# Tail of a graph-and-experts kernel by tiles of 128 rows with a PSUM bank each and new orders, and the adj_lo products of x2 behind the other eight of a group

## The chip, the cores and the metric

One Trainium2 chip, all 8 cores. Each core computes 512 of the 4096 output rows from its own block of the adjacency matrix; the cores don't exchange anything. The metric is the time on the device, in microseconds (us), of the slowest core. Engines: TensorE (PE; PEld is its weight load), VectorE (DVE), ScalarE (ACT), GpSimd (POOL), SyncE (SP), which issues all DMAs here.

## What is computed

x and x2 are 4096 x 128, adj is 4096 x 4096, all float32.

```python
def conv(x, a, eps, W, b):                  # 3 layers, 128 x 128
    ax = a @ x
    h = ax + (1.0 + eps[0]) * ax
    for i in range(3):
        h = relu(h @ W[i].T + b[i])
    return h

def gnn(x1, x2, adj):
    merged = concatenate((conv(x1, adj, eps1, W1, b1), conv(x2, adj, eps2, W2, b2)), axis=1)
    return merged @ Wm.T + bm

def ffn(x):                                 # 4 experts, the best 2 kept
    gates = softmax(x @ gW + gb)
    topv, topi = top_k(gates, 2);  topw = softmax(topv)
    return shared_mlp(x) + sum(topw * experts(x)[topi])

x = x + gnn(layernorm(x), x2, adj)
x = x + ffn(layernorm(x))
```

## The kernel before

**Loaded stage.** A core holds its 4096 x 512 part of adj transposed, as 16 chunks of two node blocks; two chunks are a group, so there are groups 0 to 7, and x and x2 come in groups of the same rows. Group 0 is multiplied in float32 (L738). From group 1 on every operand is split in a high part of reduced precision and the rest: ScalarE makes adj_hi (L395) and z_hi of the normalised x (L401, L407), VectorE makes adj_lo (L488), z_lo of x (L535), z_hi of x2 (L512) and the layer-norm statistics, GpSimd makes the power that gives 1/std (L340) and z_lo of x2 (L345). A product is then three matmuls of 512 columns into one PSUM bank, agg[1] for x2 and agg[0] for x: high x high (L742), high x low of z (L746), low of adj x high (L750). A group is 12 of them for x2, for each of the four node blocks high, low_z, low_adj, and then 12 for x. The last group (7) is done in halves of 256 columns.

**Tail.** The core's 512 rows are two halves of 256 (halves 0 and 1, two tiles of 128 rows each). Every step of the tail is one instruction, or few, for a half: the last group's products (`last_half`, and for half 1 `last_chunks` 0 to 3 for x and 4 to 7 for x2), the scaled sum (`input`), three convolution layers for x (ScalarE's relus) and for x2 (VectorE's) as `conv` k with k = 2 x layer + branch, `merge`, x1 = merge + x + bias, its layer norm (`moments`, `aggregate`, GpSimd's `rstd`, `normalise`), the transposes and the split of the normalised rows (`features`), the gate's `logits` and its softmax and choice (small VectorE operations of 8 to 32 columns and two `exp` on ScalarE), eight products `mlp` 0 to 7 (first layers of the shared network and four experts, the shared second layer 5, the experts' second layers 6 and 7), `rows` and `spread`, which bring the gate weights to the layout of the hidden values, `pair`, which multiplies by them, `out`, the addition of x1 and one store for each half.

**Order.** Each engine works through its own queue in order; waits are on semaphores. In the tail four tables (TENSOR_TAIL, SCALAR_TAIL, VECTOR_TAIL, GPSIMD_TAIL) of (half, step, number) set each engine's order, and `take` issues them. SP issues the loads first and, at the end, waits for each half's result to store it. GpSimd has behind the groups x_bias, then first_lo (L360, the low part of the first layers' weights, which waits for ScalarE's first_hi, L421), then its table: the powers of the two halves and the bias rows (`brow`, five small operations, L367 to L381).

**PSUM.** There are eight banks. HALF_BANKS gives each half four, named W, X, Y, Z, and a step writes its half's 256 columns in one of them: the convolutions in X and Y, merge in Z, the products mlp 0 to 7 in X, Z, Y, W, X, Z, Y, Z. Since mlp 7 stands in the bank of mlp 5, it waits for six relus (`needed`).

## Time and profile before

| | us |
|---|---|
| median of 3 runs | 84.56 (84.3 to 84.92) |
| the profiled execution, slowest core | 84.27 |
| its span on that core (core 2) | 82.5 |
| spans of all cores | 81.1 to 82.5, granted clock 0.998 to 1.0 |
| PE busy | 74.3 (90%), 367 matmuls |
| DVE busy | 52.5 (64%) |
| ACT busy | 45.2 (55%) |
| POOL busy | 26.7 (32%) |

The page's slices of the span, a digit for the busy tenths of each of 40 slices (2.06 us each):

```
PE   4992499989999999999999999999988997899970
DVE  1333027399499999989999953532477479656250
ACT  6004000794979797987979790046322558496400
POOL 4040015408409366390845705101706035000000
PEclk9999999999999999999999999999999999999999
DMA  0899999999999999999999961000000000000011
```

PEclk is the granted clock in tenths of full speed. The DMA line shows the loaded stage, which ends in slice 24; behind it lies the tail. The times in views below are counted from the span's start on the core that is named (core 2 if none is). A matmul's record covers its way to its last result, so records of matmuls that follow one another overlap, and the time that one holds the engine is the distance of two starts.

### The profile page before, as it was taken

How to read it: one execution, taken by the hardware profiler on the slowest of the kernel's cores; microseconds unless marked ns; L12 is line 12 of the kernel's file. 1: busy time of each engine (PE TensorE's matmuls, PEld its weight loads, DVE VectorE, ACT ScalarE, POOL GpSimd, SP SyncE). 2: the span in 40 equal slices, each digit the busy share in tenths (PEclk: the TensorE clock that was granted, in tenths of full speed). 3: DMA queues.
4: the chain of work that ended last, by engine and by line, in shares of the span. 5: the costliest groups of instructions: out<-in, count | busy, mean ns of one | idle time of the engine just before them, and what ended most of it. 6: DMA issues, size and time to landing. Idle time of an engine off the chain costs nothing.

```text
span 82.5 us, 1202 instructions; the slowest of 8 cores (81.1 to 82.5 us)
## 1 busy us (share of the span) xinstructions
PE 74.3 (90%) x367; PEld 54.4 (66%) x367; DVE 52.5 (64%) x189; ACT 45.2 (55%) x87; POOL 26.7 (32%) x33
## 2 busy tenths in 40 slices
PE   4992499989999999999999999999988997899970
PEld 1340244457867888888888889997863793866760
DVE  1333027399499999989999953532477479656250
ACT  6004000794979797987979790046322558496400
POOL 4040015408409366390845705101706035000000
PEclk9999999999999999999999999999999999999999
DMA  0899999999999999999999961000000000000011
GB/s 20 252 161 240 313 316 340 337 329 326 359 298 321 321 346 350 327 333 295 318 235 316 314 213 45 8 0 0 0 0 0 0 0 0 4 8 0 0 64 64
DMA packets 5602, 14.78 MB, mean 179 GB/s; under 512 B 1230, under 2 KB 1884, under 8 KB 4828
## 3 DMA queue, kind: packets, MB, share of 16 engines
q1 hardware_dynamic: 5596, 14.71, 57.0%
q8 instruction: 3, 0.05, 0.2%
q14 instruction: 3, 0.02, 0.1%
HBM read 14.45 MB, written 0.26 MB: 178 GB/s over the span
## 4 chain that ended last, share of the span: by engine, by line
PE 62%; DMA 17%; SPq 7%; DVE 5%; ACT 3%; issue 2%; ACTq 0%
DMA adj_raw<-in_adj_dram 17%; PE banks L750 14%; PE banks L742 13%; PE banks L746 13%; PE banks L833 6%; PE banks L936 4%; SPq L291 3%; PE banks L900 3%; PE banks L848 3%; SPq L288 2%; SPq L285 2%; ACT work L429 2%; DVE adj_lo L488 1%; PE banks L864 1%; ACT adj_hi L395 1%
## 5 line engine op out<-in xcount | busy, mean ns | idle before, releaser
L742 PE MATMUL banks<-adj_hi,z_hi 128*128 128x512 f32 (+1 forms) x64 | 24.3, 382 | 0.0
L750 PE MATMUL banks<-adj_lo,z_hi 128*128 128x512 f32 (+1 forms) x64 | 23.3, 367 | 0.4 <-DVE adj_lo L488 0.4
L746 PE MATMUL banks<-adj_hi,z_lo 128*128 128x512 f32 (+1 forms) x64 | 19.8, 363 | 0.0
L395 ACT ACTIVATE adj_hi<-adj_raw 128x1024 fp32r<-128x1024 f32 x14 | 14.1, 1051 | 9.5 <-DMA adj_raw<-in_adj_dram 9.4
L488 DVE TENSOR_TENSOR adj_lo<-adj_raw,adj_hi 128x1024 fp32r<-128x1024 f32 x14 | 17.0, 1219 | 3.1 <-ACT adj_hi L395 3.1
L401 ACT ACTIVATE z_raw<-z_raw,shift,rstd 128x128 f32<-128x128 f32 x30 | 12.4, 484 | 7.0 <-DVE shift L530 6.9
L345 POOL TENSOR_TENSOR z_lo<-z_raw,z_hi 128x512 fp32r<-128x512 f32 x7 | 9.0, 1290 | 20.5 <-DVE z_hi L512 20.5
L340 POOL TENSOR_TENSOR rstd<-var,mhalf 128x4 f32<-128x4 f32 (+1 forms) x10 | 11.7, 1169 | 12.1 <-DVE var L524 12.1
L429 ACT ACTIVATE work<-banks,bcol 128x256 f32<-128x256 f32 x22 | 9.6, 472 | 8.5 <-PE banks L833 5.2
L750 PEld LDWEIGHTS banks<-adj_lo,z_hi 128*128 128x128 f32 x64 | 12.1, 188 | 3.1 <-DVE adj_lo L488 1.3
L742 PEld LDWEIGHTS banks<-adj_hi,z_hi 128*128 128x128 f32 x64 | 12.1, 188 | 2.8 <-ACT z_hi L407 0.5
L746 PEld LDWEIGHTS banks<-adj_hi,z_lo 128*128 128x128 f32 x64 | 11.9, 189 | 2.1
L738 PE MATMUL banks<-adj_raw,z_raw 128*128 128x512 f32 x16 | 7.1, 597 | 2.5 <-DMA adj_raw<-in_adj_dram 2.5
L493 DVE BATCH_NORM_STATS2 stats<-z_raw 128x6 f32<-128x128 f32 x32 | 6.9, 278 | 3.0 <-DMA z_raw<-in_x_dram 3.0
L833 PE MATMUL banks<-work,w_plain 128*128 128x256 f32 x28 | 8.2, 396 | 0.5 <-ACT work L429 0.3
L738 PEld LDWEIGHTS banks<-adj_raw,z_raw 128*128 128x128 f32 x16 | 3.0, 190 | 6.3 <-issue 6.3
L755 PE MATMUL banks<-idle 128*128 128x512 bf16 x17 | 5.5, 499 | 1.2 <-DVE idle L545 1.2
L512 DVE CAST z_hi<-z_raw 128x512 fp32r<-128x512 f32 x7 | 2.9, 420 | 4.7 <-DMA z_raw<-in_x_dram 4.7
L833 PEld LDWEIGHTS banks<-work,w_plain 128*128 128x128 f32 x28 | 4.3, 189 | 2.1 <-issue 1.8
L535 DVE TENSOR_TENSOR z_lo<-z_raw,z_hi 128x512 fp32r<-128x512 f32 x7 | 4.8, 685 | 1.2 <-ACT z_hi L407 1.2
L590 DVE TENSOR_SCALAR work<-banks,bcol 128x256 f32<-128x256 f32 x6 | 2.9, 481 | 3.2 <-PE banks L833 3.2
L755 PEld LDWEIGHTS banks<-idle 128*128 128x128 bf16 x17 | 2.0, 123 | 4.3 <-issue 2.2
(84 smaller groups left out, 80.3 us busy)
## 6 DMA issues: line engine op xcount, KB each, us to landing
adj_raw<-in_adj_dram SPq DMA_DIRECT2D x5, 1024.0 KB, 19.4
z_raw<-in_x_dram SPq DMA_DIRECT2D x16, 256.0 KB, 15.7
adj_raw<-in_adj_dram SPq DMA_DIRECT2D x6, 512.0 KB, 11.4
w_plain<-in_weights_dram SPq DMA_DIRECT2D x1, 1152.0 KB, 18.3
x_bias<-in_own_x_dram SPq DMA_DIRECT2D x1, 256.0 KB, 17.8
out_dram<-y SPq DMA_DIRECT2D x2, 128.0 KB, 1.7
cst<-in_consts_dram SPq DMA_DIRECT2D x1, 201.0 KB, 17.4
w_exp<-in_w_exp_dram SPq DMA_DIRECT2D x1, 128.0 KB, 15.0
```

The lines of the kernel that those rows point to most:

```text
L340: nc.gpsimd.tensor_tensor(rstd[:, slot, ts], var[:, slot, ts], mhalf[:, ts], ALU.pow).then_inc(rstd_sem, 1)
L345: nc.gpsimd.tensor_tensor(z_lo[:, 1, node_group(g), :], x2_slot(g), z_hi[:, 1, node_group(g), :].bitcast(F32), ALU.subtract).then_inc(x2_l ...
L395: nc.scalar.activation(adj_hi[:, (c - NATIVE) % SPLIT_RING], adj_raw[:, c], ACT.Copy).then_inc(adj_hi_ready, 1)
L401: last = nc.scalar.activation(z_raw[:, 0, T * g + t, :], z_raw[:, 0, T * g + t, :], ACT.Identity, scale=rstd[:, g, t:t + 1], bias=shift[:, ...
L429: return nc.scalar.activation(dst, src, ACT.Relu, bias=bcol[:, bias_col:bias_col + 1])
L488: nc.vector.tensor_tensor(adj_lo[:, c], adj_raw[:, c], adj_hi[:, (c - NATIVE) % SPLIT_RING].bitcast(F32), ALU.subtract).then_inc(adj_lo_re ...
L738: return nc.tensor.matmul(agg[v], z_raw[:, v, CW * c + k, :], by_rows(adj_raw[:, c], k), start=c == 0 and k == 0, stop=False)
L742: return nc.tensor.matmul(dst, z_hi[:, v, CW * c + k, :], by_rows(adj_hi[:, (c - NATIVE) % SPLIT_RING], k)[:, cols], start=start, stop=False)
L746: return nc.tensor.matmul(dst, z_lo[:, v, CW * c + k, :], by_rows(adj_hi[:, (c - NATIVE) % SPLIT_RING], k)[:, cols], start=False, stop=stop)
L750: return nc.tensor.matmul(dst, z_hi[:, v, CW * c + k, :], by_rows(adj_lo[:, c], k)[:, cols], start=False, stop=stop)
L755: nc.tensor.matmul(banks[:, 7, :], idle[:, 0:P], idle[:], start=True, stop=True)
L833: return nc.tensor.matmul(dst, wtile(w_plain, k), rhs, start=start, stop=stop)
```

## The change

In the groups 1 to 6 the four `low_adj` products of x2 stand behind all eight `high` and `low_z` of the group, where they stood behind their own pair. In the tail the sums, convolutions, merge, x1, layer norm, features, the last product of `out`, the last addition and the stores are done for tiles of 128 rows, each tile in a bank of its own (two banks for each branch). `conv` k is now k = 4 x layer + 2 x branch + tile. `last_half` 0 is cut into `last_high` and `last_low`. The sums signal `summed`, the relus `conv_in`. Half 0's bank W is bank 6 and half 1's Z is bank 0; mlp 7 moves to bank W and waits for 5 relus in place of 6; `spread` moves from W, X to Z, X. first_hi is made in two parts. All four tables are new.

```diff
-        HALF_BANKS = ((0, 5, 3, 2), (1, 4, 7, 6))
+        HALF_BANKS = ((6, 5, 3, 2), (1, 4, 7, 0))
...
-        CONV_BANK, MERGE_BANK, FEATURES_BANK, GATE_BANK = "XY", "Z", "Y", "W"
-        MLP_BANK, ROWS_BANK, SPREAD_BANK, OUT_BANK = "XZYWXZYZ", "X", "WX", "ZY"
+        CONV_BANK, MERGE_BANK, FEATURES_BANK, GATE_BANK, LAST_BANK = ("ZX", "WY"), "ZX", "WY", "W", "XY"
+        MLP_BANK, ROWS_BANK, SPREAD_BANK, OUT_BANK = "XZYWXZYW", "X", "ZX", "WY"
+
+        def ps_tile(which, part, i):
+            return banks[:, HALF_BANKS[part.half]["WXYZ".index(which)], tile_cols(part.tiles[i])]
...
             for part in halves:
-                sp.wait_ge(out_ready[part.half], 1)
-                sp.dma_start(out_rows[:, part.ts, :], by_tile(y[:, part.cols])).then_inc(stored, 16)
-            sp.wait_ge(stored, 32)
+                for i, t in enumerate(part.tiles):
+                    sp.wait_ge(out_ready[part.half], i + 1)
+                    sp.dma_start(out_rows[:, t, :], y[:, tile_cols(t)]).then_inc(stored, 16)
+            sp.wait_ge(stored, 16 * T)
...
 GPSIMD_TAIL = (
-    (0, "rstd", 0), (0, "brow", 0), (1, "rstd", 0), (0, "brow", 1),
+    (0, "brow", 0), (0, "brow", 1), (0, "rstd", 0), (0, "rstd", 1), (1, "rstd", 0), (1, "rstd", 1),
 )
...
+            def conv(part, k):
+                layer, i = k // 4, k % 2
+                dve.wait_ge(bias_cols_landed, 16)
+                dve.wait_ge(conv_mm[1][part.half], 2 * layer + i + 1)
+                nc.vector.tensor_scalar(work[:, BRANCH[1], tile_cols(part.tiles[i])], ps_tile(CONV_BANK[1][i], part, i),
+                                        bcol[:, LAYERS + layer:LAYERS + layer + 1], 0.0, ALU.add, ALU.max
+                                        ).then_inc(conv_in[1][part.half], 1)
...
                     low_z(agg[1], c, 1, k, everything)
+                for c, k in nodes:
                     if k == 0:
                         pe.wait_ge(adj_lo_ready, ready(c))
                     low_adj(agg[1], c, 1, k, everything)
...
             def conv(part, k):
-                layer, v = k // 2, k % 2
-                pe.wait_ge(weights_landed, 16)
-                pe.wait_ge(conv_in[v][part.half], layer + 1)
-                plain(ps(CONV_BANK[v], part), LAYERS * v + layer, work[:, BRANCH[v], part.cols]
+                layer, v, i = k // 4, k // 2 % 2, k % 2
+                if part.half == 0 and layer == 0:
+                    pe.wait_ge(weights_landed, 16)
+                if layer == 0:
+                    pe.wait_ge(summed[v][part.half], i + 1)
+                else:
+                    pe.wait_ge(conv_in[v][part.half], 2 * (layer - 1) + i + 1)
+                plain(ps_tile(CONV_BANK[v][i], part, i), LAYERS * v + layer, work[:, BRANCH[v], tile_cols(part.tiles[i])]
                       ).then_inc(conv_mm[v][part.half], 1)
...
-                needed = {4: 1, 5: 2, 6: 3, 7: 6}
+                needed = {4: 1, 5: 2, 6: 3, 7: 5}
...
-                    pe.wait_ge(gated[part.half], k)
-                for i, t in enumerate(part.tiles):
+                    pe.wait_ge(gated[part.half], min(k, 2))
+                for i in (k - 2,) if k >= 2 else range(HALF_T):
```

How the orders move, at three places. First TensorE around the convolutions of half 0, before (L833 is a convolution, L742, L746 and L750 one node block of `last_chunks`, 128x256 a product of 256 columns):

```order
L746 MATMUL banks<-adj_hi,z_lo 128x256 [waits z_lo_ready]
L746 MATMUL banks<-adj_hi,z_lo 128x256 x3
L833 MATMUL banks<-work,w_plain 128x256 [waits conv1_in_half0,weights_landed]
L742 MATMUL banks<-adj_hi,z_hi 128x256 [waits z_lo_ready,adj_lo_ready]
L746 MATMUL banks<-adj_hi,z_lo 128x256
L750 MATMUL banks<-adj_lo,z_hi 128x256
L833 MATMUL banks<-work,w_plain 128x256 [waits conv0_in_half0,weights_landed]
L833 MATMUL banks<-work,w_plain 128x256 [waits conv1_in_half0,weights_landed]
L742 MATMUL banks<-adj_hi,z_hi 128x256 [waits z_lo_ready,adj_lo_ready]
L746 MATMUL banks<-adj_hi,z_lo 128x256
L750 MATMUL banks<-adj_lo,z_hi 128x256
L833 MATMUL banks<-work,w_plain 128x256 [waits conv0_in_half0,weights_landed]
```

and after (L852 is a convolution, L757, L761 and L765 a node block; summed and conv_in are the signals of the sums and the relus):

```order
L761 MATMUL banks<-adj_hi,z_lo 128x256 x3
L852 MATMUL banks<-work,w_plain 128x128 [waits summed1_half0,weights_landed] x2
L757 MATMUL banks<-adj_hi,z_hi 128x256 [waits z_lo_ready,adj_lo_ready]
L761 MATMUL banks<-adj_hi,z_lo 128x256
L765 MATMUL banks<-adj_lo,z_hi 128x256
L852 MATMUL banks<-work,w_plain 128x128 [waits summed0_half0,weights_landed]
L852 MATMUL banks<-work,w_plain 128x128 [waits conv1_in_half0] x2
L852 MATMUL banks<-work,w_plain 128x128 [waits summed0_half0,weights_landed]
L757 MATMUL banks<-adj_hi,z_hi 128x256 [waits z_lo_ready,adj_lo_ready]
L761 MATMUL banks<-adj_hi,z_lo 128x256
L765 MATMUL banks<-adj_lo,z_hi 128x256
L852 MATMUL banks<-work,w_plain 128x128 [waits conv0_in_half0]
```

Each convolution of 256 columns is now two of 128, with its own waits, and the chunks between them stand elsewhere: before the first of these rows the order of before has half 1's four x2 chunks, which now stand behind half 0's convolutions.

Second, GpSimd and VectorE at half 0's layer norm. GpSimd's queue from the first layers' weights to its end, before (L360 first_lo, L340 the power of a half, L367 to L381 the bias rows):

```order
L360 TENSOR_TENSOR first_lo<-w_plain,first_hi 128x768 [waits first_hi_ready]
L340 TENSOR_TENSOR rstd<-var,mhalf 128x2 [waits half_var_half0]
L367 CAST brow_hi<-brow 14x128 [waits brow_landed]
L369 TENSOR_TENSOR brow_lo<-brow,brow_hi 14x128 [waits brow_step]
L340 TENSOR_TENSOR rstd<-var,mhalf 128x2 [waits half_var_half1]
L374 TENSOR_TENSOR brow_part<-brow_hi,cst 14x128 [waits brow_step,consts_landed]
L377 TENSOR_TENSOR brow_lo<-brow_lo,cst 14x128
L381 TENSOR_TENSOR brow_ext<-brow_part,brow_lo 14x128 [waits brow_step]
```

and after (L375, L355 and L382 to L396):

```order
L375 TENSOR_TENSOR first_lo<-w_plain,first_hi 128x768 [waits first_hi_ready]
L382 CAST brow_hi<-brow 14x128 [waits brow_landed]
L384 TENSOR_TENSOR brow_lo<-brow,brow_hi 14x128 [waits brow_step]
L389 TENSOR_TENSOR brow_part<-brow_hi,cst 14x128 [waits brow_step,consts_landed]
L392 TENSOR_TENSOR brow_lo<-brow_lo,cst 14x128
L396 TENSOR_TENSOR brow_ext<-brow_part,brow_lo 14x128 [waits brow_step]
L355 TENSOR_TENSOR rstd<-var,mhalf 128x1 [waits half_var_half0] x2
L355 TENSOR_TENSOR rstd<-var,mhalf 128x1 [waits half_var_half1] x2
```

All five operations on the bias rows now stand ahead of the first power, and the powers are four of one column. VectorE in the same place, before (L575 the sum of half 1's x, L590 relus, L598 x1, L493 to L524 the statistics, L505 normalise):

```order
L590 TENSOR_SCALAR work<-banks,bcol 128x256 [waits conv1_mm_half0,bias_cols_landed] x3
L575 SCALAR_TENSOR_TENSOR work<-banks,scale,work 128x256 [waits partial_x_ready,agg0_done_half1,scale_ready]
L590 TENSOR_SCALAR work<-banks,bcol 128x256 [waits conv1_mm_half1,bias_cols_landed]
L598 TENSOR_TENSOR work<-banks,x_bias 128x256 [waits x_bias_ready,merge_mm_half0]
L493 BN_STATS stats<-work 128x6 [waits x1_ready_half0]
L493 BN_STATS stats<-work 128x6
L497 COPY waiter<-stats 128x1 [waits half_part_half0]
L499 BN_AGGR mv<-stats 128x2 x2
L524 TENSOR_SCALAR var<-mv 128x2 [waits half_stats_half0]
L590 TENSOR_SCALAR work<-banks,bcol 128x256 [waits conv1_mm_half1,bias_cols_landed]
L505 TENSOR_SCALAR work<-work,mv,rstd 128x128 [waits half_rstd_half0]
L505 TENSOR_SCALAR work<-work,mv,rstd 128x128
```

and after (L592 the sums of half 1's x2, L614 x1, L509 to L540 the statistics, L606 relus, L521 normalise):

```order
L592 SCALAR_TENSOR_TENSOR work<-banks,scale,work 128x128 [waits partial_x2_ready,agg1_done_half1,scale_ready] x2
L614 TENSOR_TENSOR work<-banks,x_bias 128x128 [waits x_bias_ready,merge_mm_half0]
L509 BN_STATS stats<-work 128x6 [waits x1_ready_half0]
L606 TENSOR_SCALAR work<-banks,bcol 128x128 [waits conv1_mm_half1,bias_cols_landed]
L513 COPY waiter<-stats 128x1 [waits half_part_half0]
L515 BN_AGGR mv<-stats 128x2
L606 TENSOR_SCALAR work<-banks,bcol 128x128 [waits conv1_mm_half1,bias_cols_landed]
L540 TENSOR_SCALAR var<-mv 128x1 [waits half_stats_half0]
L606 TENSOR_SCALAR work<-banks,bcol 128x128 [waits conv1_mm_half1,bias_cols_landed]
L521 TENSOR_SCALAR work<-work,mv,rstd 128x128 [waits half_rstd_half0]
L606 TENSOR_SCALAR work<-banks,bcol 128x128 [waits conv1_mm_half1,bias_cols_landed]
L521 TENSOR_SCALAR work<-work,mv,rstd 128x128 [waits half_rstd_half0]
```

Between x1 of tile 1 and the normalises stand half 1's relus of x2, one between any two steps of the layer norm.

Third, TensorE at the change from half 0's mixture part to half 1's, before (L857 the transposes of half 1, L900 an expert's second layer, two for one `mlp` product, L875 and the next the logits of half 1):

```order
L857 MATMUL banks<-cst,work 128x128 [waits half_ln_half1,consts_landed]
L857 MATMUL banks<-cst,work 128x128
L900 MATMUL banks<-work,w_exp 64x256 [waits w_exp2_landed,mlp_h_half0]
L900 MATMUL banks<-work,w_exp 64x256
L875 MATMUL banks<-first_hi,feat_hi 128x4 [waits first_lo_ready,feat_lo_half1,feat_hi_half1]
L876 MATMUL banks<-first_lo,feat_hi 128x4
L877 MATMUL banks<-first_hi,feat_lo 128x4
```

and after (L876 transposes, L918 second layers, L893 logits):

```order
L876 MATMUL banks<-cst,work 128x128 [waits half_ln_half1,consts_landed]
L918 MATMUL banks<-work,w_exp 64x256 [waits w_exp2_landed,mlp_h_half0]
L918 MATMUL banks<-work,w_exp 64x256
L876 MATMUL banks<-cst,work 128x128 [waits half_ln_half1,consts_landed]
L918 MATMUL banks<-work,w_exp 64x256 [waits w_exp2_landed,mlp_h_half0]
L918 MATMUL banks<-work,w_exp 64x256
L893 MATMUL banks<-first_hi,feat_hi 128x4 [waits first_lo_ready,feat_lo_half1,feat_hi_half1]
L894 MATMUL banks<-first_lo,feat_hi 128x4
L895 MATMUL banks<-first_hi,feat_lo 128x4
```

The transposes are a tile each, and the second pair of expert products of half 0 (mlp 7), which stood behind these logits, half 1's mlp 0 to 2 and half 0's gate rows, stands ahead of them.

## Rows read from the trace of the kernel before

**Rows 1.** Timeline of group 2, cores 2 and 0: start, us, instruction [idle before]
```profile
21.78 1.04 ACT L395 ACTIVATE adj_hi<-adj_raw 128x1024 fp32r<-128x1024 f32 x1
...
23.19 0.50 PE L750 MATMUL banks<-adj_lo,z_hi 128*128 128x512 f32 x1 [0.15 <-DVE adj_lo L488]
...
24.93 0.63 ACT L407 ACTIVATE z_hi<-z_raw 128x512 fp32r<-128x512 f32 x1
...
25.63 0.49 PE L742 MATMUL banks<-adj_hi,z_hi 128*128 128x512 f32 x1
...
24.74 0.63 ACT L407 ACTIVATE z_hi<-z_raw 128x512 fp32r<-128x512 f32 x1
...
25.43 0.50 PE L742 MATMUL banks<-adj_hi,z_hi 128*128 128x512 f32 x1
```

**Rows 2.** Windows: stretch, us, busy PE, PEld, DVE, ACT, POOL (count), clock, DMA, GB/s
```profile
25.63:50.22 24.59, 24.59 (x110) 20.36 (x109) 22.76 (x71) 21.21 (x35) 12.49 (x10) 1.00 0.93 301
50.22:65.55 15.33, 14.58 (x91) 11.87 (x90) 7.42 (x22) 4.99 (x11) 4.51 (x5) 1.00 0.02 3
65.55:79.90 14.35, 13.63 (x101) 10.69 (x100) 8.97 (x47) 7.98 (x23) 1.89 (x4) 1.00 0.02 6
```

**Rows 3.** Timeline in the tail: one layer of x of half 0
```profile
55.41 1.13 PE L833 MATMUL banks<-work,w_plain 128*128 128x256 f32 x4
...
56.18 0.47 ACT L429 ACTIVATE work<-banks,bcol 128x256 f32<-128x256 f32 x1 [0.55 <-PE banks L833]
...
56.80 1.15 PE L833 MATMUL banks<-work,w_plain 128*128 128x256 f32 x4
```

**Rows 4.** Chain of waits (start, us, what), then the timeline's last matmuls
```profile
50.61 0.12 PE banks L750
...
54.69 0.43 PE banks L833 x2
...
78.57 1.33 PE L936 MATMUL banks<-w_plain,work 128*128 128x128 f32 x10
```

**Rows 5.** Groups by line and shape: busy us, mean ns of one
```profile
L590 DVE TENSOR_SCALAR work<-banks,bcol 128x256 f32<-128x256 f32 x6 | 2.9, 481 | 3.2 <-PE banks L833 3.2
...
L936 PE MATMUL banks<-w_plain,work 128*128 128x128 f32 x24 | 3.7, 287 | 0.0
...
L505 DVE TENSOR_SCALAR work<-work,mv,rstd 128x128 f32<-128x128 f32 x4 | 1.6, 432 | 0.4 <-POOL rstd L340 0.4
...
L340 POOL TENSOR_TENSOR rstd<-var,mhalf 128x2 f32<-128x2 f32 x2 | 1.4, 700 | 6.5 <-DVE var L524 6.5
...
L493 DVE BATCH_NORM_STATS2 stats<-work 128x6 f32<-128x128 f32 x4 | 1.0, 286 | 0.1
...
L467 ACT ACTIVATE ge<-gd 128x8 f32<-128x8 f32 x2 | 0.4, 207 | 0.0
...
L625 DVE TENSOR_TENSOR logits_sb<-banks,gate_bias 128x8 f32<-128x8 f32 x2 | 0.3, 167 | 0.1
```

**Rows 6.** Timeline of GpSimd in the tail; of the bias rows first and last
```profile
57.46 1.83 POOL L360 TENSOR_TENSOR first_lo<-w_plain,first_hi 128x768 fp32r<-128x768 f32 x1 [5.66 <-ACT first_hi L421]
...
62.91 0.28 POOL L367 CAST brow_hi<-brow 14x128 fp32r<-14x128 f32 x1
...
68.73 0.48 POOL L381 TENSOR_TENSOR brow_ext<-brow_part,brow_lo 14x128 fp32r<-14x128 f32 x1
```

**Rows 7.** Timeline: the merge of half 0
```profile
59.48 1.16 PE L848 MATMUL banks<-w_plain,work 128*128 128x128 f32 x8
```

**Rows 8.** Timeline: the logits of half 1
```profile
70.41 0.24 PE L875 MATMUL banks<-first_hi,feat_hi 128*128 128x4 f32 x1 [0.54 <-ACT feat_hi L456]
```

**Rows 9.** Timeline of the end, then the page's DMA issues
```profile
79.94 0.42 DVE L723 TENSOR_TENSOR y<-banks,work 128x256 f32<-128x256 f32 x1 [0.81 <-PE banks L936]
...
80.39 0.34 SPq L325 DMA_DIRECT2D out_dram<-y  x1
...
out_dram<-y SPq DMA_DIRECT2D x2, 128.0 KB, 1.7
```

252 lines of the change are left out of this document (129 added, 123 removed).

## The prediction

> **What bounds the kernel now.** I read the page first (its lines stand in the section on the profile): TensorE is busy in nine tenths of nearly every slice at the full granted clock, and the DMA share falls away two thirds through. So there is a loaded stage, to 50.22 us, and a tail on data that is already on the chip. Then the timeline at the start of the groups. TensorE waits for adj_lo there, 0.15 us before 23.19 on core 2, but that isn't the last wait of the stage: the x part of group 2 starts at 25.63, just behind z_hi, which ScalarE ends at 24.93 + 0.63 = 25.56; on core 0 z_hi ends at 25.37 and the x part starts at 25.43 [rows 1]. From 25.63 to 50.22 TensorE is busy for the whole 24.59 us [rows 2]. z_hi hangs on adj's landing, ScalarE, VectorE and GpSimd, none of which waits for TensorE there. Last, the tail by stretches: 15.33 us to the logits of half 0, 14.35 us from there to the last matmul [rows 2]. It isn't as full as its busy times look, since the record of one matmul overlaps the next one's. By spacing, a 256-column product of split data holds the engine for 0.12 us, and a float32 product of 256 columns (two passes) for 0.43 [rows 4]. In these units the tail's work is 48 products x 0.12 = 5.8, 12 convolutions x 0.43 = 5.2, 8 merge products x 0.24 = 1.9 and the mixture part about 13: 26 us in 29.7. The other 3.7 us are round trips: matmul, ScalarE or VectorE, matmul.
>
> **The round trip and the narrow prices.** A layer of x goes from 55.41 (matmul) over 56.18 (relu starts) to 56.80 (next matmul): 1.39 us [rows 3]. Ten passes of 128 columns take 1.33 us with a last one of 0.29 [rows 4, 5]: (1.33 - 0.29)/9 = 0.12 each, so 0.24 for a float32 product, whose result is there 0.12 + 0.29 + 0.05 = 0.46 after its start. No row has a relu of 128 columns. Below it lies 0.207 us (8 columns), above it the 0.47 of 256 [rows 3, 5]; the line between gives 0.34, and I take 0.37. With 0.15 for the wait, a layer per tile is 0.98. On VectorE 8 columns cost 0.167, and 256 cost 0.42 (two tensors) or 0.481 (tensor with scalars) [rows 5, 9]: lines give 0.29 and 0.32, I take 0.29 and 0.35; the upper bound is the 0.432 of the 128-column normalise, the lower one 0.26. GpSimd's power takes 0.70 for two columns; for one I take 0.5, between the 0.28 of its smallest operation there and 0.70 [rows 5, 6].
>
> **Term 1, the x2 part of a group: 0.** The first product with adj_lo goes behind eight others, 1.82 us into the group in place of 0.45. That removes the adj_lo wait, 0.15 us and some 0.15 of restart in this group. But the x part can't start before z_hi. With the stall gone TensorE just comes to that wait earlier, at about 25.2, and stands there for 0.4 us. The adj_hi that is now needed earlier, that of the second chunk, 0.91 into the group (23.3) and not 1.36, is ready at 21.78 + 1.04 = 22.82 [rows 1]. What hides the removed wait is this wait for z_hi; were it gone, the edit would bring some 0.4.
>
> **Term 2, the tail to half 0's logits: -0.75.** I walk the orders by hand, each step at the later of its engine and its inputs. Half 0's sum of x now stands right behind that of x2, so it is ready at 53.26, 12 products (1.44 us) earlier. TensorE then has 39 products x 0.12 and 12 narrow convolutions x 0.24, 7.56 us from 50.22, ahead of merge 0: 57.78. The last relu of tile 0 ends at 57.65, plus 0.14: 57.79. Both say 57.8, where the merge started at 59.48 [rows 7]. Twelve convolutions a half cost 12 x 0.24 - 6 x 0.43 = 0.3 us more than six wide ones, 0.6 in all; the walk has it in. Behind merge 0 stand one convolution, three chunks (1.08) and merge 1, to 60.07. Now VectorE sets the pace: half 1's sum of x2 is there at 59.75, and VectorE has in order two sums 0.66, x1 of tile 1 0.29, its moments 0.28, six relus 2.05, two normalises 0.77, and copy, aggregate and variance 0.3: 4.3 us less 0.1 of overlap, so 64.0. Merge (1,0) runs 63.84 to 64.32, merge (1,1) to 64.80, and the logits start there; before it was 65.55 [rows 2]. GpSimd fits in, barely: it has the split of the first layer's weights (1.83) from 57.36, and then all five small operations on the bias rows, 0.28 to 0.48 each, 2.1 us with their gaps, ahead of the power [rows 6]. It is free at 61.4, where tile 0's variance is there at 59.6 and tile 1's at 62.1; VectorE comes to the normalises at 62.4 and 63.0.
>
> **Term 3, from there on: -0.58.** Behind the logits come the five first layers, one convolution, product 6 of half 0 and the transposes of half 1, whose normalise ends at 68.0. Expert product 7 of half 0 (four passes, 0.58 us) now stands ahead of half 1's logits and not behind them, since its bank is no longer that of product 5. It fills a wait: half 1's features are split at 69.53, so the logits start at 69.65, where they started at 70.41 after an idle 0.54 [rows 8]. So they are ahead by the same 0.76 as half 0's, with 0.58 more done. From there the old tail took 9.33 us, to 78.57 + 10 x 0.12 = 79.74 [rows 4], nearly without a wait. A new wait of 0.4 (half 0's gate rows stand one first layer earlier) is set against as much in short waits that stood there. TensorE ends at 78.4, not 79.74.
>
> **Term 4, the end: -0.1.** The last addition is 128 columns: 0.29, not 0.42. Four stores of 64 KB stand for two of 128 KB: an issue takes 0.34 and the last two additions end 0.3 apart, so the last issue is 0.05 late. A store's landing, 1.7 us, I keep [rows 9]. The Trainium skill (DMA: Bandwidth & Descriptors, on the fixed and the variable part of a transfer) has about 2.0 us plus the bytes by 436 GB/s; by it halving would save 0.15 more, and no row here shows it.
>
> Sum: -0.75 - 0.58 - 0.1 = -1.4 us. The profiled execution took 84.27 us with a span of 82.5, so about 82.9 with a span of 81.1. The median of the runs is 84.56, 0.3 above it: **83.2 us**.
>
> **The rivals.**
> - *VectorE becomes the bound; this one ends on the other side.* The tail gets 17 more VectorE instructions, each with its fixed part of some 0.16 us. In the stretch 59.8 to 64.0 lie 11 narrow ones (two sums, x1, six relus, two normalises). At 0.43 each (the normalise's row), 0.08 above what I take, it is 0.9 us longer, which eats term 2: 84.1. At 0.48, no shorter than the wide relu, it is 1.5 us longer, and half 1's chain of x1, normalise and features some 0.4: 85.1. It turns slower than before where the excess is 1.4/14 = 0.10, from about 0.45 on. For it: that row. Against: the moments of 128 columns at 0.286 [rows 5]. The Trainium skill speaks for it (VectorE: DVE Perf Modes, on the TRN2 errata): a fixed latency per instruction, paid once by a large tile and by each of many small ones. The trace agrees that there is one (0.167 us at 8 columns).
> - *GpSimd is late.* The first power ends at 61.9, 0.5 us before VectorE comes to the normalise. If the split, the bias rows and the power (4.4 us) all run a quarter longer beside a full VectorE, 1.1 us, the normalises start 0.6 to 0.7 late: 83.9. For it: GpSimd's queue is full from 57.4 on; against: nothing waits for the bias rows themselves before half 0's output.
> - *The x2 part does pay.* If z_hi is early in the executions that count, up to 0.6 more: 82.6. Against: both cores shown end on z_hi.
> - *The change doesn't do what it says.* TensorE is the bound anyway, since narrow passes take 0.145 (merge's eight in 1.16, drain included [rows 7]) and not 0.12: the convolutions' 48 are 1.2 us more work: 84.4.
>
> **How the numbers follow.** The forecast has 0.62, VectorE as the bound 0.12, GpSimd late 0.11, the x2 part paying 0.07, TensorE as the bound 0.08. A measurement of this kernel can tell about 1% (0.85 us) from no change, so faster is below 83.71: nine tenths of the forecast, the x2 case, a third of the GpSimd case, together 0.67. Slower is above 85.4, the first rival at its far end with the second on top: 0.05. The rest is 0.28. The forecast's own range is 82.4 to 83.8. For 8 in 10 it has to take in the GpSimd case and the near ends of the others: 82.3 to 84.4.
>
> **What would show each step.** With a tail that starts at 50.22: term 1, TensorE waits for z_hi in group 2, not for adj_lo, and the x part starts 0.07 behind z_hi's end. Term 2, merge 0 near 57.8, VectorE gapless from 59.8 to 64.0, logits at 64.8; it falls if VectorE's 128-column rows read above 0.40. Term 3, product 7 ahead of half 1's logits, these at 69.6. Term 4, the last addition 0.29, the landing 1.7. The old tail is 30.14 us from its first product to the end of the last addition (80.36). If the new one isn't at least 0.9 us shorter, the forecast is wrong.

## The result, and the profile after

The changed kernel takes 82.22 us (median of 4 runs, 82.06 to 82.51) where the kernel before took 84.59 in the same measurement (84.3 to 84.92): ratio 0.9723, interval 0.9676 to 0.977. It is 2.4 us faster; 1.4 was forecast, and 82.22 lies just below the range of 82.3 to 84.4. The profiled execution took 82.11 us, its slowest core (core 6) has a span of 80.3 us, and the granted clock is 1.0.

The loaded stage gave nothing: the tail starts at 49.3 to 50.4 us on the eight cores, where it started at 48.7 to 50.2. All of the gain lies in the tail, whose steps stand at the same distance from its first product on every core but one (core 2, below). In us from that first product, from the timeline of core 6 (the forecast's numbers less 50.22):

| | merge 0 | logits of half 0 | logits of half 1 | end of the last addition |
|---|---|---|---|---|
| before | 9.27 | 15.34 | 20.20 | 30.15 |
| forecast | 7.57 | 14.58 | 19.43 | 28.71 |
| after | 7.37 | 13.86 | 18.69 | 27.70 |

Below, the tail of a kernel is this last column. In the timelines rows of other engines and of small steps between the rows shown are left out.

From the page: the share of the engines, the wait of TensorE for z_hi and the stores.

```profile
PE 74.4 (93%) x391; PEld 56.1 (70%) x391; DVE 53.4 (67%) x208; ACT 46.6 (58%) x97; POOL 27.4 (34%) x35
...
L757 PE MATMUL banks<-adj_hi,z_hi 128*128 128x512 f32 (+1 forms) x64 | 24.5, 385 | 1.0 <-ACT z_hi L423 0.9
...
out_dram<-y SPq DMA_DIRECT2D x4, 64.0 KB, 1.6
```

The windows of core 6, cut where [rows 2] were cut (loaded stage behind the x part of group 2, then the tail to the logits of half 0, then to the last matmuls):

```profile
25.05:50.42 25.37, 24.94 (x109) 20.29 (x109) 22.44 (x71) 21.04 (x35) 12.51 (x10) 1.00 0.96 304
50.42:64.28 13.86, 13.86 (x116) 13.53 (x114) 9.06 (x36) 6.86 (x20) 6.05 (x9) 1.00 0.04 7
64.28:77.65 13.37, 13.21 (x103) 10.80 (x101) 8.57 (x53) 7.81 (x24) 1.07 (x2) 1.00 0.02 7
```

13.86 for 15.33 and 13.37 for 14.35. In the first row this core waits once more for z_hi, in group 3. The timeline of core 6 in groups 2 and 3, ScalarE (L417 normalises, L423 makes z_hi) and then TensorE, answers to [rows 1]:

```profile
22.68 1.65 ACT L417 ACTIVATE z_raw<-z_raw,shift,rstd 128x128 f32<-128x128 f32 x4 [0.42 <-DVE shift L546]
...
24.37 0.63 ACT L423 ACTIVATE z_hi<-z_raw 128x512 fp32r<-128x512 f32 x1
...
25.05 0.50 PE L757 MATMUL banks<-adj_hi,z_hi 128*128 128x512 f32 x1 [0.48 <-ACT z_hi L423]
...
31.25 0.50 PE L757 MATMUL banks<-adj_hi,z_hi 128*128 128x512 f32 x1 [0.43 <-ACT z_hi L423]
```

The adj_lo wait is gone on all eight cores, and TensorE stands 0.48 us in front of z_hi instead, as term 1 said. Next the narrow shapes, from the groups by line and shape, beside [rows 5] (L606 relus of x2, L355 power, L521 normalise, L509 moments, L739 the last addition) and ScalarE's relu L446:

```profile
L446 ACT ACTIVATE work<-banks,bcol 128x128 f32<-128x128 f32 x12 | 4.4, 365 | 3.0 <-PE banks L852 2.6
L606 DVE TENSOR_SCALAR work<-banks,bcol 128x128 f32<-128x128 f32 x12 | 3.9, 346 | 2.1 <-PE banks L852 1.9
L355 POOL TENSOR_TENSOR rstd<-var,mhalf 128x1 f32<-128x1 f32 x4 | 2.2, 556 | 3.2 <-DVE var L540 3.2
L521 DVE TENSOR_SCALAR work<-work,mv,rstd 128x128 f32<-128x128 f32 x4 | 1.4, 340 | 0.1
...
L509 DVE BATCH_NORM_STATS2 stats<-work 128x6 f32<-128x128 f32 x4 | 1.1, 286 | 0.1
...
L739 DVE TENSOR_TENSOR y<-banks,work 128x128 f32<-128x128 f32 x4 | 1.1, 289 | 2.3 <-PE banks L956 2.3
```

I had taken 0.37, 0.35, 0.5, 0.35 and, for moments and the last addition, 0.29: the durations were right to 0.06 us. How the engine puts them one behind another wasn't. The timeline of core 6 from merge 0 to the logits of half 0, the rows that carry it (compare [rows 7]; L869 is a merge, L852 a convolution; the tail starts at 50.42 here, 0.2 later than in the forecast's frame):

```profile
57.78 0.61 PE L869 MATMUL banks<-w_plain,work 128*128 128x128 f32 x4
58.23 0.39 PE L852 MATMUL banks<-work,w_plain 128*128 128x128 f32 x2
...
59.78 0.61 DVE L592 SCALAR_TENSOR_TENSOR work<-banks,scale,work 128x128 f32<-128x128 f32 x2 [0.27 <-PE banks L765]
59.97 2.74 PE L852 MATMUL banks<-work,w_plain 128*128 128x128 f32 x20
...
61.35 1.10 POOL L355 TENSOR_TENSOR rstd<-var,mhalf 128x1 f32<-128x1 f32 x2
...
61.82 0.35 DVE L606 TENSOR_SCALAR work<-banks,bcol 128x128 f32<-128x128 f32 x1 [0.17 <-PE banks L852]
...
62.09 0.34 DVE L521 TENSOR_SCALAR work<-work,mv,rstd 128x128 f32<-128x128 f32 x1
62.34 0.35 DVE L606 TENSOR_SCALAR work<-banks,bcol 128x128 f32<-128x128 f32 x1
...
62.60 0.34 DVE L521 TENSOR_SCALAR work<-work,mv,rstd 128x128 f32<-128x128 f32 x1
...
62.86 0.83 DVE L606 TENSOR_SCALAR work<-banks,bcol 128x128 f32<-128x128 f32 x2
...
63.34 1.18 PE L869 MATMUL banks<-w_plain,work 128*128 128x128 f32 x8
...
64.28 0.25 PE L893 MATMUL banks<-first_hi,feat_hi 128*128 128x4 f32 x1
```

Two things are to be read here. The four passes of a merge start at 57.78 and what follows starts at 58.23: 0.45 for four, 0.11 a pass, where I took 0.12. And VectorE's starts at 61.82, 62.09, 62.34, 62.60 and 62.86 lie 0.26 apart while each record lasts 0.34 or 0.35: the records of instructions that follow one another overlap by 0.08. I had allowed 0.1 us of overlap for the whole stretch. The 15 records from 59.78 to the end of the last relu, 63.69, add up to 4.47 us; they overlap by 0.91 in all, and VectorE waits twice for TensorE, 0.18 and 0.14.

Last the logits of half 1, on the same core, beside [rows 8]: the first row is expert product 7 of half 0 (two matmuls of two passes), and the wait ahead of the logits is down to 0.16.

```profile
68.29 0.65 PE L918 MATMUL banks<-work,w_exp 128*64 128x256 f32 x4
69.10 0.24 PE L893 MATMUL banks<-first_hi,feat_hi 128*128 128x4 f32 x1 [0.16 <-issue]
```

### The profile page after: what moved, and what is told of

Same layout as the page of the kernel before. It is cut to its first block, busy times and chain, and to the rows that moved or that the text cites. A ratio compares the mean times of both kernels' runs of the same rounds, so it can differ in the third digit from the quotient of the medians.

```text
span 80.3 us, 1298 instructions; the slowest of 8 cores (79.3 to 80.3 us)
## 1 busy us (share of the span) xinstructions
PE 74.4 (93%) x391; PEld 56.1 (70%) x391; DVE 53.4 (67%) x208; ACT 46.6 (58%) x97; POOL 27.4 (34%) x35
## 4 chain that ended last, share of the span: by engine, by line
PE 57%; DMA 23%; SPq 9%; ACT 4%; DVE 2%; issue 1%
DMA adj_raw<-in_adj_dram 23%; PE banks L757 11%; PE banks L761 10%; PE banks L765 10%; PE banks L852 8%; PE banks L956 4%; SPq L305 3%; PE banks L918 3%; SPq L302 3%; PE banks L869 3%; SPq L299 2%; ACT z_raw L417 2%; PE banks L882 2%; DVE adj_lo L504 2%; PE banks L884 1%; PE banks L883 1%
## 5 line engine op out<-in xcount | busy, mean ns | idle before, releaser
L757 PE MATMUL banks<-adj_hi,z_hi 128*128 128x512 f32 (+1 forms) x64 | 24.5, 385 | 1.0 <-ACT z_hi L423 0.9
L765 PE MATMUL banks<-adj_lo,z_hi 128*128 128x512 f32 (+1 forms) x64 | 20.3, 365 | 0.0
L761 PE MATMUL banks<-adj_hi,z_lo 128*128 128x512 f32 (+1 forms) x64 | 19.8, 363 | 0.0
L417 ACT ACTIVATE z_raw<-z_raw,shift,rstd 128x128 f32<-128x128 f32 x30 | 12.4, 484 | 7.5 <-DVE shift L546 7.5
L360 POOL TENSOR_TENSOR z_lo<-z_raw,z_hi 128x512 fp32r<-128x512 f32 x7 | 9.0, 1287 | 21.1 <-DVE z_hi L528 21.1
L757 PEld LDWEIGHTS banks<-adj_hi,z_hi 128*128 128x128 f32 x64 | 12.1, 189 | 5.0 <-ACT z_hi L423 2.3
L355 POOL TENSOR_TENSOR rstd<-var,mhalf 128x4 f32<-128x4 f32 (+1 forms) x12 | 12.5, 1045 | 8.7 <-DVE var L540 8.7
L446 ACT ACTIVATE work<-banks,bcol 128x256 f32<-128x256 f32 (+1 forms) x28 | 11.3, 429 | 6.7 <-PE banks L852 3.0
L765 PEld LDWEIGHTS banks<-adj_lo,z_hi 128*128 128x128 f32 x64 | 11.9, 188 | 2.0 <-DVE adj_lo L504 0.3
L761 PEld LDWEIGHTS banks<-adj_hi,z_lo 128*128 128x128 f32 x64 | 11.9, 189 | 2.0 <-issue 0.2
L509 DVE BATCH_NORM_STATS2 stats<-z_raw 128x6 f32<-128x128 f32 x32 | 6.9, 277 | 2.8 <-DMA z_raw<-in_x_dram 2.7
L852 PE MATMUL banks<-work,w_plain 128*128 128x128 f32 (+1 forms) x52 | 8.3, 292 | 0.0
L770 PE MATMUL banks<-idle 128*128 128x512 bf16 x17 | 6.1, 537 | 1.2 <-DVE idle L561 1.2
L852 PEld LDWEIGHTS banks<-work,w_plain 128*128 128x128 f32 x52 | 6.9, 191 | 0.2
L606 DVE TENSOR_SCALAR work<-banks,bcol 128x128 f32<-128x128 f32 x12 | 3.9, 346 | 2.1 <-PE banks L852 1.9
```

Of the source, the lines that this page charges most:

```text
L355: nc.gpsimd.tensor_tensor(rstd[:, slot, ts], var[:, slot, ts], mhalf[:, ts], ALU.pow).then_inc(rstd_sem, 1)
L360: nc.gpsimd.tensor_tensor(z_lo[:, 1, node_group(g), :], x2_slot(g), z_hi[:, 1, node_group(g), :].bitcast(F32), ALU.subtract).then_inc(x2_l ...
L417: last = nc.scalar.activation(z_raw[:, 0, T * g + t, :], z_raw[:, 0, T * g + t, :], ACT.Identity, scale=rstd[:, g, t:t + 1], bias=shift[:, ...
L446: return nc.scalar.activation(dst, src, ACT.Relu, bias=bcol[:, bias_col:bias_col + 1])
L757: return nc.tensor.matmul(dst, z_hi[:, v, CW * c + k, :], by_rows(adj_hi[:, (c - NATIVE) % SPLIT_RING], k)[:, cols], start=start, stop=False)
L761: return nc.tensor.matmul(dst, z_lo[:, v, CW * c + k, :], by_rows(adj_hi[:, (c - NATIVE) % SPLIT_RING], k)[:, cols], start=False, stop=stop)
```

## The experiments

Ratios are to the kernel before on the same chip. They are the better measure between chips, but intervals of 0.2 to 0.7% either way stay; the tail's length, which repeats within 0.02 us on nearly every core, tells more.

**The two parts of the change.** The x2 order alone in the kernel before:

```diff
                     low_z(agg[1], c, 1, k, everything)
+                for c, k in nodes:
                     if k == 0:
```

> The kernel before with one edit: the four low_adj products of x2 behind the other eight of a group. Theory A (the last wait of the loaded stage is z_hi of group 2, which no TensorE order moves): time as before, 84.6 us within 0.3, TensorE waiting 0.4 to 0.5 us for z_hi in group 2 and for adj_lo nowhere from there on, tail 30.1 us long. Theory B (the stall on adj_lo was on the path, and part of the 1 us by which the forecast fell short comes from here): 0.5 to 1 us less than before, 83.6 to 84.1.

Measured: 84.60 us, ratio 0.9983 (0.9954 to 1.0012), tail 30.15. The tail's part alone (the changed kernel without those lines):

> The changed kernel with the x2 products in their old order. Theory A: as the changed kernel, 82.2 us within 0.3, tail 27.7 us long; the adj_lo waits are back and cost nothing. Theory B: 0.5 to 1 us more than the changed kernel, 82.7 to 83.2.

Measured: 82.45 us, ratio 0.972 (0.9688 to 0.9752), tail 27.70. So the x2 order is worth nothing within these intervals, and the tail is the whole gain. The timelines of group 2 on core 6 show the exchange. With the x2 order alone:

```profile
24.87 0.50 PE L742 MATMUL banks<-adj_hi,z_hi 128*128 128x512 f32 x1 [0.48 <-ACT z_hi L407]
```

and with the tail alone:

```profile
22.60 0.50 PE L765 MATMUL banks<-adj_lo,z_hi 128*128 128x512 f32 x1 [0.30 <-DVE adj_lo L504]
```

One wait stands in the place of the other.

**Is z_hi then the wait to remove?** It hangs on ScalarE, which waits for VectorE's small shift. The shift goes ahead of adj_lo in every group, with both parts of the change and (second run) with the tail's alone:

```diff
-                split_chunk(CPG * g)
                 x_shift(g)
+                split_chunk(CPG * g)
                 split_chunk(CPG * g + 1)
```

> The changed kernel, and VectorE makes a group's shift ahead of its first adj_lo (one small operation moved past one of 1.22 us). Before, ScalarE waited 0.42 us for shift after its two adj_hi, and z_hi hangs on it. Theory A (z_hi of group 2 is the last wait): z_hi of group 2 comes 0.4 us earlier against the landing of adj, the idle of TensorE before it falls from 0.48 to about 0.1, and the kernel takes 0.3 to 0.4 us less than the changed one, 81.8 to 81.9. Theory B (adj_lo or the landing of later chunks is the bound): no change, or slower by up to 0.2 since adj_lo is later.

> The same move of the shift, with the x2 products in their old order. Theory A says that the x2 order is worth nothing only as long as z_hi stands behind it: with z_hi 0.4 us earlier the adj_lo wait should bind in the old order, so this is 0.1 to 0.3 us slower than shift_first, 82.0 to 82.2, with the x part of group 2 starting behind the x2 part and not behind z_hi. A theory by which the x2 order never matters gives the same time as shift_first.

Measured: 86.75 us, ratio 1.0244 (1.0212 to 1.0275), and 86.56 us, ratio 1.0216 (1.017 to 1.0262). Both theories missed: it is slower than the kernel before. The page of the first:

```profile
L546 DVE SCALAR_TENSOR_TENSOR shift<-mv,rstd 128x4 f32<-128x4 f32 x8 | 2.4, 296 | 7.7 <-POOL rstd L355 7.7
```

and its timeline on core 2, the slowest, at the end of the loaded stage:

```profile
50.72 1.22 DVE L546 SCALAR_TENSOR_TENSOR shift<-mv,rstd 128x4 f32<-128x4 f32 x1 [0.90 <-POOL rstd L355]
...
53.13 0.39 PE L757 MATMUL banks<-adj_hi,z_hi 128*128 128x256 f32 x1 [2.08 <-DVE adj_lo L504]
```

GpSimd's power of four columns takes 1.38 us and begins only when VectorE has made the variance. With an adj_lo in between it is hidden; without it VectorE waits 0.90 us in each group, its loop is 5.7 us long where it was 4.7, and TensorE's is 5.4: VectorE had become the bound of the stage. That is not the whole loss. On the cores whose granted clock stayed at 1.0 the span is 82.1 to 83.2 us, some 2.9 above the changed kernel's 79.3 to 80.3; the slowest core of each of the six executions had a mean clock of 0.98. On core 2 the last shift took 1.22 us for 0.16, because it met an operation of GpSimd (more on such meetings below), TensorE stood 2.08 us for adj_lo, and behind that its granted clock was 0.50 (1.2 GHz) from 55.3 to 57.4.

**The shift ahead only where VectorE waits anyway.** In the first groups it does: in group 2 of the changed kernel it stands 1.4 us for adj_hi, whose part of adj lands late.

```diff
+                if g <= 2:
+                    x_shift(g)
                 split_chunk(CPG * g)
-                x_shift(g)
+                if g > 2:
+                    x_shift(g)
                 split_chunk(CPG * g + 1)
```

> Theory A (in the loaded stage the wait of ScalarE for VectorE's shift in group 2, 0.42 us on core 6 of the changed kernel, is what delays z_hi, and z_hi is TensorE's last wait of the stage): with the shift ahead of adj_lo in groups 1 and 2 alone, where VectorE waits over a microsecond for adj_hi anyway, z_hi of group 2 ends 0.4 us earlier, TensorE's wait of 0.48 before the x part of group 2 shrinks to 0.1, the tail keeps its 27.70 and starts 0.3 earlier: 81.9 us, 0.3 below the changed kernel (ratio to before 0.968 to 0.970). Rival (adj's landing sets the pace of the early groups, and a later group's wait takes the place): the wait before z_hi of group 2 shrinks but another of the same size stands in group 3 or 4, ratio 0.972. It falls to the other side if VectorE's wait for GpSimd's power, 0.90 us in the run with the shift first in every group, comes back in group 3: ratio 0.98.

Measured: 81.21 us beside 83.94, ratio 0.9678 (0.9659 to 0.9697); tail 27.70 on all cores. The timeline of ScalarE in group 2, core 6:

```profile
22.06 1.63 ACT L417 ACTIVATE z_raw<-z_raw,shift,rstd 128x128 f32<-128x128 f32 x4
23.73 0.64 ACT L423 ACTIVATE z_hi<-z_raw 128x512 fp32r<-128x512 f32 x1
```

z_hi begins 0.64 us earlier than in the changed kernel, and on cores 0, 2 and 6 TensorE has no wait at all from 23 to 40 us. It beats the kernel before, and by its median the changed kernel too, though the two intervals overlap. The same with the x2 order of before:

> As the run with the early shift, but with the x2 part of a group in the order of before. Theory A (the new x2 order is worth nothing only because z_hi is late; the adj_lo wait of some 0.3 us lies just ahead of it): with z_hi 0.4 us earlier the adj_lo wait is the last one of group 2, so this kernel is 0.1 to 0.3 us slower than the same with the new x2 order (ratio 0.970 to 0.973). Rival (adj_lo is early enough in any case): the same time within 0.1 us.

Measured: 81.70 us, ratio 0.9719 (0.969 to 0.9747). Core 2, timeline:

```profile
23.04 0.50 PE L768 MATMUL banks<-adj_lo,z_hi 128*128 128x512 f32 x1 [0.47 <-DVE adj_lo L504]
```

Now adj_lo is the last wait of the stage. The early shift without the x2 order is worth nothing (0.9719 beside the 0.972 of the tail alone), and neither is the x2 order without the early shift (0.9723). Both together are 0.0041 below the early shift alone in the same measurement, 0.3 us, with intervals that just overlap, and the tail starts 0.46 us earlier in the mean of the cores (48.90 for 49.36). Against the changed kernel it is 0.0045 from one chip to another, but only 0.0022 (0.2 us) against the changed kernel with other stores on the same chip (0.97, below). So the two edits together bring 0.2 to 0.4 us. And one step too far, groups 1 to 4 (`g <= 4`, `g > 4`):

> The shift ahead of adj_lo in groups 1 to 4 in place of 1 and 2. Theory A (in group 3 VectorE waits for adj_hi on some cores and not on others; from group 4 on it has no slack and the power of GpSimd comes 0.9 us behind VectorE): VectorE waits up to 0.9 us more in each of groups 3 and 4, but it is 1 us ahead of TensorE there and its loop, 4.73 us, is shorter than TensorE's 5.44, so nothing reaches TensorE for two groups: within 0.2 us of the run with groups 1 and 2. Rival (each wait goes through to TensorE at once, as 2.3 us in six groups did with the shift first everywhere): 0.5 to 1.0 us slower than it.

Measured: 82.07 us, ratio 0.9784 (0.9758 to 0.9811): 0.9 us slower than groups 1 and 2, the rival's size, but not quite its mechanism. The tail starts at 48.3 to 50.0 us, where the run with groups 1 and 2 has 48.1 to 49.5, so less than half of the loss is a later start. On four cores the tail itself is 28.0 to 28.6. Core 7, timeline:

```profile
50.84 1.28 POOL L371 TENSOR_TENSOR x_bias<-x_bias,bbc 128x512 f32<-128x512 f32 x1 [2.59 <-DMA x_bias<-in_own_x_dram]
50.98 1.69 DVE L551 TENSOR_TENSOR z_lo<-z_raw,z_hi 128x512 fp32r<-128x512 f32 x1 [1.25 <-ACT z_hi L423]
```

VectorE's last z_lo came late, some 1.05 us behind the tail's first product where it stands within 0.3 of it on seven cores of the changed kernel, and so fell beside GpSimd's addition of the bias; more on that meeting below.

**Where the tail's gain comes from.** First an order like the new one without the tiles: the kernel before with its wide steps, half 1's chunks between half 0's convolutions. VectorE's table moves with it: half 1's sums go behind half 0's relus, and the first relu of half 1 behind half 0's merge, moments and aggregate.

```diff
-    (0, "last_half", 1), (1, "last_chunks", 4), (1, "last_chunks", 5), (1, "last_chunks", 6), (1, "last_chunks", 7),
-    (0, "last_half", 0), (0, "conv", 1), (1, "last_chunks", 0), (0, "conv", 0), (0, "conv", 3), (1, "last_chunks", 1),
+    (0, "last_half", 1), (0, "last_half", 0), (0, "conv", 1), (1, "last_chunks", 0), (0, "conv", 0), (0, "conv", 3),
+    (1, "last_chunks", 1), (1, "last_chunks", 2), (0, "conv", 2), (0, "conv", 5), (1, "last_chunks", 3),
...
-    (0, "input", 1), (1, "partial", 1), (1, "input", 1), (0, "conv", 1), (0, "conv", 3), (0, "conv", 5),
-    (1, "input", 0), (1, "conv", 1), (0, "merge", 0), (0, "moments", 0), (0, "aggregate", 0), (1, "conv", 3),
+    (0, "input", 1), (1, "partial", 1), (0, "conv", 1), (0, "conv", 3), (0, "conv", 5),
+    (1, "input", 0), (1, "input", 1), (0, "merge", 0), (0, "moments", 0), (0, "aggregate", 0), (1, "conv", 1), (1, "conv", 3),
```

> The kernel before, 256 columns everywhere, with the order alone moved at the head of the tail: half 0's sum of x right behind that of x2, and half 1's eight chunks as fill between half 0's convolutions. Theory A (the order brings merge 0 forward, the tiles shorten the round trips and let layer norm of tile 0 start early; each does a part): merge 0 at 58.1 (where before started it at 59.5 and the changed kernel at 57.8, counted from a tail that starts at 50.2) and a tail 0.5 to 1.0 us shorter than before, 29.1 to 29.6 us, time 83.6 to 84.1. Rival (the narrow tiles do it all, an order without them only moves the wait): tail 30.1 us within 0.2.

Measured: 84.55 us beside 84.11, ratio 1.0058 (1.0028 to 1.0088). Merge 0 does come earlier, 8.51 for 9.27, but the logits of half 0 come at 15.86, later than the 15.34 of before, and the tail is 30.67 for 30.15: longer than either theory said. The timeline of half 1's convolutions, core 2:

```profile
61.63 1.10 PE L833 MATMUL banks<-work,w_plain 128*128 128x256 f32 x4 [1.21 <-DVE work L590]
```

VectorE comes to half 1's first relu behind half 0's moments and aggregate, and TensorE stands 1.21 us. So this order brings nothing with wide steps. Another wide order, with that relu first, was not run, and neither were the tiles in the old order, so how much of the gain is the tiles' and how much the orders' stays open. Then expert product 7 of half 0, with its relu on ScalarE, back behind the logits of half 1:

```diff
-    (0, "mlp", 5), (1, "features", 0), (0, "mlp", 6), (1, "features", 1), (0, "mlp", 7), (1, "logits", 0),
-    (1, "mlp", 0), (0, "rows", 0), (1, "mlp", 1), (1, "mlp", 2), (1, "mlp", 3), (1, "mlp", 4), (0, "out", 0),
+    (0, "mlp", 5), (1, "features", 0), (0, "mlp", 6), (1, "features", 1), (1, "logits", 0),
+    (1, "mlp", 0), (0, "rows", 0), (1, "mlp", 1), (1, "mlp", 2), (0, "mlp", 7), (1, "mlp", 3), (1, "mlp", 4), (0, "out", 0),
```

> The changed kernel, with expert product 7 of half 0 (and its relu) back behind half 1's logits and first-layer products 0 to 2, where it stood before; banks and tiles as changed. Theory A (it fills the wait ahead of half 1's logits, and TensorE is full behind them): half 1's logits start where they did, and the tail is 0.4 to 0.6 us longer, 28.1 to 28.3 us in place of 27.7, time 82.6 to 82.8. Rival (behind the logits the gate's chain on VectorE sets the pace and TensorE has room): tail 27.7 us, time 82.2.

Measured: 82.51 us, ratio 0.9795 (0.9739 to 0.985); logits of half 1 at 18.69 as before the edit, tail 28.48: the place is worth 0.78 us, not the 0.58 of its four passes. The timeline says why (core 6, TensorE alone; L884, L882 and L883 are matmuls of the first layers, L918 the product, whose weights have 64 columns):

```profile
69.94 0.28 PE L884 MATMUL banks<-feat_lo,first_hi 128*128 128x256 f32 x1
70.14 0.65 PE L918 MATMUL banks<-work,w_exp 128*64 128x256 f32 x4
70.73 0.39 PE L882 MATMUL banks<-feat_hi,first_hi 128*128 128x256 f32 x1
70.95 0.28 PE L883 MATMUL banks<-feat_hi,first_lo 128*128 128x256 f32 x1
```

The product starts 0.20 behind the matmul ahead of it and the second matmul behind it comes 0.22 after the first, where 0.12 is the rule: 0.08 + 0.59 + 0.10 = 0.77. A float32 product whose weights have 128 columns (L929, the gate rows) stands in the same row at 69.13, and from the matmul ahead of it, 69.01, to the second one behind it, 69.47, it is 0.46: two steps of 0.12 and its own two passes, no more. So the extra is not that of float32. In the change the product stands between a transpose and half 1's logits, which wait for their features in any case: that wait is 0.74 with product 7 late and 0.16 in the change, and the whole product, extra and all, is hidden in it.

**Who sets the pace between merge 0 and the logits.** Half 1's six relus of x2, each as two of 64 columns:

```diff
+                dst, src = work[:, BRANCH[1], tile_cols(part.tiles[i])], ps_tile(CONV_BANK[1][i], part, i)
+                pieces = 2 if part.half == 1 else 1
+                for q in range(pieces):
+                    cols = slice(q * P // pieces, (q + 1) * P // pieces)
+                    ins = nc.vector.tensor_scalar(dst[:, cols], src[:, cols],
+                                                  bcol[:, LAYERS + layer:LAYERS + layer + 1], 0.0, ALU.add, ALU.max)
```

> The changed kernel, with each of VectorE's six relus of half 1 cut into two of 64 columns: six more VectorE instructions in the stretch from half 1's sums to half 0's logits. Theory A (VectorE sets the pace all through that stretch): each adds its fixed part of 0.10 to 0.16 us, so 0.6 to 0.9 us in the tail, 28.3 to 28.6 us. Rival (VectorE sets the pace only at the last steps; GpSimd's power or TensorE set it before): 0.1 to 0.4 us, tail 27.8 to 28.1.

Measured: ratio 0.9731 (0.9667 to 0.9796), logits at 14.36 for 13.86, tail 28.20: 0.50 us, between the two. And the other way, with 8 of 128 columns; this kernel leaves out the other 120, and its output is not that of the program:

```diff
+                done = P if part.half == 0 else 8
+                nc.vector.tensor_scalar(work[:, BRANCH[1], tile_cols(part.tiles[i])][:, 0:done],
+                                        ps_tile(CONV_BANK[1][i], part, i)[:, 0:done],
```

> The changed kernel, but half 1's six relus of x2 on VectorE do only 8 of their 128 columns (the other columns keep what stood there). Theory A (between the merge of half 0 and its logits the round trips over VectorE set the pace, not TensorE's work): each relu takes 0.17 us in place of 0.346, so the logits of half 0 come 0.4 to 0.7 us earlier (13.86 to about 13.3 from the tail's start) and the tail is 27.1 to 27.3, not 27.70. Rival (by now TensorE's own work fills that stretch, 5.8 of its 6.5 us): less than 0.15 us.

Measured: ratio 0.9676 (0.9631 to 0.9721), logits at 13.57, tail 27.41: 0.29 us, again between. A relu took 0.222 us here, not 0.17, and 0.346 - 0.222 = 0.12 on each of six is 0.7. Six instructions more cost 0.50 us, and of 0.7 us less only 0.29 comes through; behind that something else holds, and nearest to it is TensorE's own work. So VectorE does set the pace in that stretch, but only by some 0.3 us; that TensorE's work is what holds next was not tested.

**GpSimd beside it.** The bias rows behind the power of half 0, not ahead:

```diff
-    (0, "brow", 0), (0, "brow", 1), (0, "rstd", 0), (0, "rstd", 1), (1, "rstd", 0), (1, "rstd", 1),
+    (0, "rstd", 0), (0, "rstd", 1), (0, "brow", 0), (0, "brow", 1), (1, "rstd", 0), (1, "rstd", 1),
```

> The changed kernel, with GpSimd's five bias-row operations behind half 0's two powers in place of ahead of them. Theory A (GpSimd was just in time, VectorE's order puts the normalise behind its relus anyway): the first power starts 1.8 us earlier, right behind its variance, and the tail is 0 to 0.15 us shorter. Rival (the power was on the path): the normalises start 0.2 us or more earlier and the tail is 0.2 to 0.4 us shorter.

Measured: 81.45 us, ratio 0.9677 (0.9629 to 0.9726), but the tail is 27.90, 0.20 longer on every core, where both theories had it as long or shorter. The lower time can't come from the edit, which touches nothing ahead of the tail: the interval takes in 0.972, and in the profile the tail begins at 48.7 to 49.9 (changed kernel 49.3 to 50.4). The timeline of core 6:

```profile
60.91 0.58 DVE L521 TENSOR_SCALAR work<-work,mv,rstd 128x128 f32<-128x128 f32 x1
60.95 0.45 POOL L384 TENSOR_TENSOR brow_lo<-brow,brow_hi 14x128 f32<-14x128 f32 x1
```

The power wasn't on the path, and the normalise that now lies beside the bias rows takes 0.58 for 0.34. In the kernel before, the bias rows run beside all four normalises (the first at 62.91 [rows 6]), which took 0.35, 0.55, 0.40 and 0.43 on core 2; the 0.432 of [rows 5], from which I drew the first rival, is the mean of these. Two others of the same shape in group 0 took 0.342, in the trace that I had. Such a meeting then explains core 2 of the changed kernel, whose tail was 28.22, 0.5 over the other seven. Its timeline:

```profile
50.26 1.29 POOL L371 TENSOR_TENSOR x_bias<-x_bias,bbc 128x512 f32<-128x512 f32 x1 [2.68 <-DMA x_bias<-in_own_x_dram]
50.30 1.80 DVE L551 TENSOR_TENSOR z_lo<-z_raw,z_hi 128x512 fp32r<-128x512 f32 x1 [1.24 <-ACT z_hi L423]
```

z_lo takes 0.685 elsewhere. In the profile with product 7 late, core 1 has such a z_lo too (1.82), but it starts 0.24 ahead of the tail's first product, where this one starts 0.50 behind it, and that core's tail is no longer than the others'. One GpSimd subtraction of the same shape more, released by the same signal as z_lo:

```diff
+            pool.wait_ge(z_hi_act, XG - 1)
+            nc.gpsimd.tensor_tensor(by_tile(first_lo[:, 0:ROWS]), z_lo[:, 1, node_group(XG - 1), :].bitcast(F32),
+                                    z_hi[:, 1, node_group(XG - 1), :].bitcast(F32), ALU.subtract)
```

> The changed kernel with one GpSimd subtraction of 128 x 512 more (1.29 us, its result is overwritten), released together with VectorE's last z_lo of x; the same two engines met there by chance on core 2 of the changed kernel, where x's bias landed at 50.26. Theory A (VectorE stands still while such a GpSimd operation runs, and its z_lo delays the last products of half 0): z_lo takes 1.8 to 2.0 us on all cores in place of 0.69, merge 0 comes 7.9 to 8.1 us after the tail's start in place of 7.37, the tail is 28.2 to 28.4: 0.5 to 0.7 us slower than the changed kernel. Rival (core 2's long z_lo had another reason): 0.69 us, the tail stays 27.70.

Measured: ratio 0.9709 (0.9669 to 0.9749), tail 27.70. It missed, since here VectorE was first (core 6):

```profile
48.82 0.69 DVE L558 TENSOR_TENSOR z_lo<-z_raw,z_hi 128x512 fp32r<-128x512 f32 x1 [1.25 <-ACT z_hi L430]
48.93 1.73 POOL L372 TENSOR_TENSOR first_lo<-z_lo,z_hi 128x512 fp32r<-128x512 f32 x1 [2.84 <-ACT z_hi L430]
```

z_lo kept its 0.69, and GpSimd's took 1.73 where such a one takes 1.29. So the same, 768 columns wide and released 1.2 us earlier, by VectorE's last adj_lo (`pool.wait_ge(adj_lo_ready, ready(CHUNKS - 1))`):

> As the run with one GpSimd subtraction beside VectorE's last z_lo, but of 128 x 768 (1.84 us) and released by VectorE's last adj_lo, some 1.2 us ahead of z_lo, so that GpSimd's operation is the one already running. Theory A (the operation that starts second waits for the first to end: in the run beside, z_lo started 0.11 us ahead and kept its 0.69 us while GpSimd's took 1.74 in place of 1.29; on core 2 of the changed kernel x's bias started 0.04 us ahead and z_lo took 1.80): now z_lo takes 1.1 to 1.4 us on all cores, GpSimd's operation its 1.84, merge 0 comes at 7.5 to 7.8 us in place of 7.37 and the tail is 27.8 to 28.1. Rival (VectorE is the favoured one whoever starts, and core 2's was something else): z_lo 0.69 us, GpSimd's operation over 2.3 us, tail 27.70.

Measured: ratio 0.9742 (0.9678 to 0.9805). Core 5:

```profile
48.63 1.84 POOL L372 TENSOR_TENSOR first_lo<-z_lo,z_hi 128x768 fp32r<-128x768 f32 x1 [1.62 <-DVE adj_lo L511]
49.75 1.27 DVE L558 TENSOR_TENSOR z_lo<-z_raw,z_hi 128x512 fp32r<-128x512 f32 x1 [1.26 <-ACT z_hi L430]
50.53 1.64 POOL L377 TENSOR_TENSOR x_bias<-x_bias,bbc 128x512 f32<-128x512 f32 x1
50.94 1.25 DVE L564 TENSOR_SCALAR scale<-bbc 128x2 f32<-128x2 f32 x1
```

GpSimd's ends at 50.47; z_lo, started at 49.75, ends 0.55 behind that, so it waited. On seven cores its 1.28 cost nothing (tail 27.70; I had expected 27.8 to 28.1), since z_lo has some slack. On core 5 the bias landed early as well, and an operation on two columns (0.15 us elsewhere) took 1.25; the tail there is 28.63. In these rows whichever starts second waits. The Trainium skill has this as its rule (SBUF — State Buffer, Who interferes with whom): GpSimd and VectorE share a port pair that the first takes for its whole instruction, where VectorE's has two inputs in SBUF or runs in a two-port mode. By these rows the trace agrees, and the relus, which read PSUM, kept their 0.35 beside GpSimd. Two things don't fit it. Beside GpSimd's power of four columns (41.32 to 42.70 on core 6 of the changed kernel) an adj_lo with two inputs in SBUF started second, at 41.75, and kept its 1.22. And the slow normalise above has its record's start 0.04 us ahead of the bias row's, so starts that close don't say which was first. Then the version with the early shift and the bias behind z_lo (`pool.wait_ge(z_lo_ready, XG - 1)` ahead of it):

> The kernel with the early shift in groups 1 and 2, and GpSimd's addition of the bias waits for VectorE's last z_lo of x. Theory A (in a few executions the bias lands early on some core and GpSimd's addition lies beside z_lo, 0.5 us, which can be the slowest core): no core has a tail over 27.7, and the time is the same as with the early shift alone or up to 0.3 us lower (ratio 0.965 to 0.968). Rival (the collision is too rare, or never on the slowest core): the same within 0.1 us. The addition is needed only at the first merge, over 5 us later.

Measured: 81.25 us, ratio 0.9679 (0.9645 to 0.9713), every tail 27.70: no difference from the early shift alone, in whose profile every tail is 27.70 as well. How often the slowest core has such a meeting is not known.

**The stores.** Two of 128 KB for four of 64:

```diff
-                for i, t in enumerate(part.tiles):
-                    sp.wait_ge(out_ready[part.half], i + 1)
-                    sp.dma_start(out_rows[:, t, :], y[:, tile_cols(t)]).then_inc(stored, 16)
-            sp.wait_ge(stored, 16 * T)
+                sp.wait_ge(out_ready[part.half], 2)
+                sp.dma_start(out_rows[:, part.ts, :], by_tile(y[:, part.cols])).then_inc(stored, 16)
+            sp.wait_ge(stored, 32)
```

> Stores by halves in place of by tiles, two of 128 KB for four of 64 KB. Theory A (term 4: an issue takes 0.34 us, the last two additions end 0.3 apart, and the landing doesn't depend on the size): the same time as the changed kernel within 0.1 us (ratio 0.971 to 0.973), 2.1 to 2.2 us from the end of the last addition to the end of the span. Rival (half the bytes land sooner, 0.15 us): 0.15 us slower, 2.3 us from the last addition to the end.

Measured: ratio 0.97 (0.968 to 0.9719), the same as the changed kernel. The end on core 6, by halves:

```profile
75.85 1.51 SPq L339 DMA_DIRECT2D out_dram<-y  x2
76.48 0.52 DVE L738 TENSOR_TENSOR y<-banks,work 128x128 f32<-128x128 f32 x2 [0.66 <-PE banks L955]
```

and by tiles, in the changed kernel, beside [rows 9]:

```profile
76.12 2.61 SPq L340 DMA_DIRECT2D out_dram<-y  x4
...
77.60 0.51 DVE L739 TENSOR_TENSOR y<-banks,work 128x128 f32<-128x128 f32 x2 [0.65 <-PE banks L956]
```

By halves the last issue ends 0.36 us behind the last addition and the span (79.2) ends 1.84 behind that; by tiles it is 0.62 and 1.57 (80.3). Core 6 is at the far end: in the median of the eight cores it is 0.37 and 1.79 by halves, 0.60 and 1.61 by tiles. The smaller store lands 0.18 us sooner, the queue of four issues takes 0.23 more: 2.2 us either way.

## Why the prediction was wrong in size

The direction and the place held, and so did what terms 1, 3 and 4 say happens. Term 2 had a price and an overlap wrong. The tail became 2.45 us shorter (30.15 to 27.70), not 1.4. The 1.0 that was missing, by the columns of the table: 0.20 to merge 0, 0.52 from there to the logits of half 0, 0.02 to those of half 1, 0.27 behind them.

- **Term 1, 0:** right, with its mechanism. z_hi is the last wait of the stage, and "were it gone, the edit would bring some 0.4" was borne out by the early shift: with it, the x2 order is worth 0.3 us by the ratios and 0.46 by the start of the tail.
- **Term 2, -0.75:** measured -1.48, and here the prediction failed. The step "twelve narrow convolutions x 0.24" was too dear. A pass takes 0.11, so a narrow convolution takes 0.223, two of them hardly more than one wide one (0.43), and of the "0.3 us more a half" under 0.1 is left: 12 x (0.24 - 0.223) = 0.2 by the first column. The step "4.3 us less 0.1 of overlap" was the larger miss. From VectorE's first sum of half 1 to the end of its last relu it is 59.78 to 63.69, 3.91 us and not 4.25, since the overlap is 0.91 and not 0.1; "VectorE gapless" fell too, as it waits 0.18 and 0.14 for TensorE there, and the records are 0.1 longer in all. I had read the overlap for TensorE (spacing, not record) and then summed VectorE's records. The trace of before had it: the two normalises of group 0, of 128 columns and 0.342 each, take 0.60 together (from 6.24 on core 2). The last 0.2 is the first merge of half 1, which started 0.35 ahead of the last relu's end (63.34), where the walk had 0.16.
- **Term 3, -0.58:** the mechanism right, the size 0.78: where product 7 stood, among matmuls with weights of 128 columns, it cost 0.18 us over its passes, which no sum by passes shows and which goes into the wait with it. The trace of before had this too (71.79 to 72.80 on core 6: 1.01 us where two steps of 0.12 and the 0.58 would be 0.82).
- **Term 4, -0.1:** with product 7 late, the stretch from the logits of half 1 to the end is 28.48 - 18.69 = 9.79 for 9.95 before, so about -0.16; from TensorE's end to the end of the last addition it is 0.33 for 0.46. "The last issue is 0.05 late" was 0.23, and "a landing, 1.7 us, I keep" was 0.18 less; the errors cancel, which is luck. The Trainium skill's rule on the bytes (DMA: Bandwidth & Descriptors, Anatomy of one DMA), which it states for DMAs that GpSimd issues and by which 0.15 more would be saved, agrees with these 0.18 of SyncE's stores, and brings nothing, because the issues eat it.
- **VectorE as the bound:** the Trainium skill's fixed price of each instruction (VectorE: DVE Perf Modes, on the TRN2 errata) is there: 64 columns took 0.275 and 8 columns 0.222 where 128 took 0.346. With the new orders it is smaller than what the tiles save in round trips. The normalise, whose 0.432 spoke for the rival, takes 0.340 in the changed kernel: that row was the price of a meeting with GpSimd, not of the width. The rival's turning point divides 1.4 by 14 where it names 11 instructions; by 11 it would be 0.48, not 0.45. VectorE got 19 more instructions by the two pages (189 and 208), not 17.
- **GpSimd late:** the power began at 61.35, 1.1 us for both tiles, and the normalises at 62.09 and 62.60 didn't wait for it. **TensorE as the bound with passes of 0.145:** 0.11. **The x2 part pays:** not in this kernel.

## What to carry to other kernels

Add up a queue by the distance between the starts of its instructions, on every engine, and not by the records' lengths: here that was 0.26 for 0.35 on VectorE and 0.11 for 0.29 on TensorE, and it made smaller tiles nearly free. A product that stands among others of another shape is priced from the start ahead of it to the second start behind it. Removing a wait pays only if it is the last one of its stage, so look at what stands right behind it; two edits that brought nothing alone brought 0.2 to 0.4 us together. Move an early signal ahead only in the groups where its engine is waiting anyway, since the same line in every group cost 4.4 us here (1.0244 beside 0.9723), lower clock included.

## What the runs showed of the hardware that was not expected

- GpSimd and VectorE held each other up in these pairs of operations on SBUF: z_lo 1.80 and 1.28 us for 0.69, a two-column operation 1.25 for 0.15, the shift 1.22 for 0.16, the normalise 0.58 for 0.34, and GpSimd's own 1.73 for 1.29 when it came second. An adj_lo that started during GpSimd's power of four columns kept its 1.22.
- A product whose weights have 64 columns, in a row of matmuls with 128, cost 0.08 us ahead and 0.10 behind over its own passes; a float32 product with weights of 128 columns in the same row cost nothing over them.
- With the shift ahead in every group, TensorE's granted clock, 1.0 on all cores of the changed kernel, was 0.98 in the mean on cores 2 and 6. The page's slices for core 2 show 0.8, 0.5 and 0.8 in three slices at the start of the tail, from 53.2 to 59.6 us; before it fell TensorE had stood 2.08 us for adj_lo. On core 6 it had stood 1.01 and 1.25 us, and the clock was 0.50 (1.2 GHz) from 53 to 55. Cores 3 and 7 stood as long as core 6 and kept it, so the length of a wait alone doesn't tell. Of the 4.4 us some 2.9 are on cores at full clock; how the rest divides between the meeting and the clock was not measured.
